# Attention loop in another order, and six of sixteen heads' exponentials taken by the scalar engine from PSUM

## What was changed

ScalarE now takes the exponential of the first six heads of a half straight from PSUM bank 0, one instruction a head, with the negated maximum as bias and the sum accumulated by the same instruction; VectorE subtracts and sums only the other ten heads, and makes the negated maxima. TensorE waits for the exponentials of a half before it writes the next half's scores. The loops of all four engines are put in another order, and routing lags by one more round: `turn_router`, `router`, `choose` and `positions` handle batch b-2, `place` and `scatter` batch b-3, in B+3 rounds where there were B+2.

```diff
--- before.py
+++ after.py
@@ -213,6 +213,7 @@
 
         mx = sb("mx", [P, 2, H])
         den = sb("den", [P, 2, H])
+        nmx = sb("nmx", [P, 2, SH])
         rden = sb("rden", [P, 4, H])
 
         top = sb("top", [P, 2, 8])
@@ -566,18 +567,19 @@
             def body(r):
                 if r.shift(2).valid:
                     keys(r.shift(2))
+                if r.shift(1).valid:
+                    values(r.shift(1))
+                if r.shift(-3).valid:
+                    scatter(r.shift(-3))
+                if r.shift(3).valid:
+                    scales1(r.shift(3))
+                if r.shift(1).valid:
+                    normalise(r.shift(1), 0)
                 if r.shift(-1).valid:
                     scales_of(r.shift(-1), ln2, rs2, ap2, mv2, vare2, rstd2, nmean2, nmr2)
                 if r.shift(1).valid:
-                    values(r.shift(1))
-                    normalise(r.shift(1), 0)
-                if r.shift(-2).valid:
-                    scatter(r.shift(-2))
-                if r.shift(3).valid:
-                    scales1(r.shift(3))
-                if r.shift(1).valid:
                     normalise(r.shift(1), 1)
-            for n in range(B + 2):
+            for n in range(B + 3):
                 body(Round(0, n, B))
             gp.wait_ge(tan.sem, 2)
             gp.wait_ge(ld["bias"], 64)
@@ -754,6 +756,7 @@
                 p = r if t else r.shift(-1)
                 if p.valid:
                     pe.wait_ge(ms.sem, ms.at(p, 2 if t else 4))
+                    pe.wait_ge(ex.sem, ex.at(p, 1 if t else 2))
                 for n, (c, g, lo, hi, bank, at) in enumerate(((0, 0, 0, 4, 0, 0), (0, 1, 0, 4, 1, 0), (1, 0, 2, 4, 2, 0),
                                                               (1, 0, 0, 2, 0, 4), (1, 1, 0, 2, 1, 4), (1, 1, 2, 4, 2, 2))):
                     rows = slice(g * KG * DH, (g + 1) * KG * DH)
@@ -841,41 +844,40 @@
                 ins.then_inc(pLOC.sem, 1)
 
             def body(r):
-                b, n, n2, p = r, r.shift(1), r.shift(2), r.shift(-1)
+                b, n, n2, p, pp = r, r.shift(1), r.shift(2), r.shift(-1), r.shift(-2)
                 if n.valid:
                     scores(n, 0)
                 if b.valid:
                     turn(b, 0, 0)
                     turn(b, 0, 1)
-                if p.valid:
-                    project(p)
+                if pp.valid:
+                    turn_router(pp)
                 if b.valid:
                     turn(b, 0, 2)
                 if n2.valid:
                     turn_in(n2)
+                if p.valid:
+                    project(p)
                 if n.valid:
                     scores(n, 1)
                 if b.valid:
                     turn(b, 1, 0)
                     turn(b, 1, 1)
-                if r.shift(-2).valid:
-                    positions(r.shift(-2))
                 if r.n == B:
                     pe.wait_ge(ld["w1a"], 16)
                     pe.wait_ge(ld["dft"], 16)
                     pe.wait_ge(ms.sem, ms.at(p))
                     kv_time(0)
                     kv_time(1)
+                if pp.valid:
+                    router(pp)
                 if n2.valid:
                     proj(n2)
                 if b.valid:
                     turn(b, 1, 2)
-                if p.valid:
-                    turn_router(p)
-                if b.valid:
                     attend(b)
-                if p.valid:
-                    router(p)
+                if pp.valid:
+                    positions(pp)
 
             first, second = Round(0, 0, B), Round(0, 1, B)
             v0()
@@ -1139,7 +1141,11 @@
 
             def probs(r, t):
                 act.wait_ge(ms.sem, ms.at(r, 2 * t + 2))
-                v = prob[:, 2 * r.parity + t, :, 0:TC]
+                u = 2 * r.parity + t
+                for h in range(SH):
+                    act.activation(prob[:, u, h, 0:TC], ps[:, 0, h * TC:(h + 1) * TC], ACT.Exp, bias=nmx[:, t, h:h + 1],
+                                   accum_out=den[:, t, h:h + 1])
+                v = prob[:, u, SH:H, 0:TC]
                 act.activation(v, v, ACT.Exp).then_inc(ex.sem, 1)
 
             def copy_attended(r):
@@ -1197,34 +1203,35 @@
                                    accum_out=gsum[:, bass.ds(r.n * 2 + t, 1)]).then_inc(gx.sem, 1)
 
             def body(r):
-                b, p, n, n2, n3 = r, r.shift(-1), r.shift(1), r.shift(2), r.shift(3)
-                if p.valid:
-                    copy_attended(p)
+                b, p, n, n2, n3, pp = r, r.shift(-1), r.shift(1), r.shift(2), r.shift(3), r.shift(-2)
                 if b.valid:
                     copy_probs(b, 0, 0)
                     copy_probs(b, 0, 1)
+                if pp.valid:
+                    copy_router(pp)
+                if b.valid:
                     copy_probs(b, 0, 2)
                 if n2.valid:
                     copy_in(n2)
                 if n.valid:
                     probs(n, 0)
-                if r.shift(-2).valid:
-                    gate(r.shift(-2))
+                if n3.valid:
+                    norm1(n3)
                 if b.valid:
                     copy_probs(b, 1, 0)
                     copy_probs(b, 1, 1)
-                if p.valid:
-                    norm2(p)
                 if n2.valid:
                     copy_proj(n2)
                 if b.valid:
                     copy_probs(b, 1, 2)
                 if n.valid:
                     probs(n, 1)
+                if pp.valid:
+                    gate(pp)
                 if p.valid:
-                    copy_router(p)
-                if n3.valid:
-                    norm1(n3)
+                    norm2(p)
+                if b.valid:
+                    copy_attended(b)
             first, second = Round(0, 0, B), Round(0, 1, B)
             act.wait_ge(consts.sem, CONSTS)
             norm1(first)
@@ -1416,16 +1423,16 @@
                 if r.shift(-2).valid:
                     dv.wait_ge(pPT.sem, pPT.at(r.shift(-2), NG * (t + 1)))
                 u = 2 * r.parity + t
-                dv.tensor_tensor(prob[:, u, 0:whole * SH, 0:TC].rearrange("p (n h) k -> p n h k", h=SH), s,
-                                 mx[:, t, 0:whole * SH].rearrange("p (n h) -> p n h", h=SH)[:, :, :, None].broadcast_to([P, whole, SH, TC]),
-                                 ALU.subtract)
+                dv.tensor_scalar(nmx[:, t], mx[:, t, 0:SH], -1.0, None, ALU.mult)
+                dv.tensor_tensor(prob[:, u, SH:whole * SH, 0:TC], ps[:, 1, 0:SH * TC].rearrange("p (h k) -> p h k", h=SH),
+                                 mx[:, t, SH:whole * SH][:, :, None].broadcast_to([P, SH, TC]), ALU.subtract)
                 dv.tensor_tensor(prob[:, u, whole * SH:H, 0:TC], s4, mx[:, t, whole * SH:H][:, :, None].broadcast_to([P, n, TC]),
                                  ALU.subtract).then_inc(ms.sem, 1)
 
             def sums(r, t):
                 u = 2 * r.parity + t
                 dv.wait_ge(ex.sem, ex.at(r, t + 1))
-                dv.tensor_reduce(den[:, t], prob[:, u, :, 0:TC], AX_X, ALU.add).then_inc(dn.sem, 1)
+                dv.tensor_reduce(den[:, t, SH:H], prob[:, u, SH:H, 0:TC], AX_X, ALU.add).then_inc(dn.sem, 1)
                 dv.wait_ge(dn.sem, dn.at(r, 2 * t + 1))
                 if r.shift(-2).valid:
                     dv.wait_ge(nz.sem, nz.at(r.shift(-2), t + 1))
@@ -1494,11 +1501,15 @@
                 assert n == sl.per
 
             def body(r):
-                p, n, pp = r.shift(-1), r.shift(1), r.shift(-2)
+                p, n, pp, p3 = r.shift(-1), r.shift(1), r.shift(-2), r.shift(-3)
+                if p3.valid:
+                    place(p3, True)
                 if n.valid:
                     less_max(n, 0)
-                if pp.valid:
-                    choose(pp)
+                if p3.valid:
+                    place(p3, False)
+                if r.shift(3).valid:
+                    norm1(r.shift(3))
                 if p.valid:
                     residual1(p)
                     norm2(p)
@@ -1506,10 +1517,7 @@
                     sums(n, 0)
                     less_max(n, 1)
                 if pp.valid:
-                    place(pp, True)
-                    place(pp, False)
-                if r.shift(3).valid:
-                    norm1(r.shift(3))
+                    choose(pp)
                 if n.valid:
                     sums(n, 1)
             dv.memset(wnat[TAIL:P, IK - 1, :], 1.0).then_inc(wtail, 1)
```

## The program it belongs to

```python
Q = (layernorm(x) @ Wq.T).reshape(B, T_q, 16, 16)
K = (context @ Wk.T).reshape(B, 77, 16, 16)
V = (context @ Wv.T).reshape(B, 77, 16, 16)
scores = jnp.einsum('bqhd,bkhd->bhqk', Q, K) / sqrt(16)
attn = jax.nn.softmax(scores, axis=-1)
out = jnp.einsum('bhqk,bkhd->bqhd', attn, V).reshape(B, T_q, D)
x = x + tanh(g_xattn[0]) * (out @ Wo.T)
# router of the experts
logits = layernorm(x).reshape(S, M) @ wg
gates = jax.nn.softmax(logits, axis=-1)
mask1 = one_hot(argmax(gates), E)
locations1 = jnp.cumsum(mask1, axis=0) - 1.0    # place within the expert, in order of the rows
```

## Where the time went without the edit

| what | value |
|---|---|
| time, median of 3 runs | 488.5 us (488.05 to 488.62) |
| the profiled execution's own time | 489.45 us |
| its span | 487.5 us |
| PE / DVE / ACT / POOL busy | 410.9 / 269.7 / 203.7 / 213.7 us |
| the chain that ended last: PE / DVE / issue / POOL / ACT | 52% / 19% / 12% / 10% / 5% |
| VectorE `mx` L1413, `den` L1428: busy, mean of one | 17.4 us, 1089 ns / 22.6 us, 1415 ns |
| GpSimd normalisation L534: busy, mean of one | 36.0 us, 2251 ns |

### One profiled run, no edit

The page is one execution under the profiler, slowest core; times in us unless marked ns, Lnnn a source line. Parts: engine busy times, 40 slices in busy tenths (PEclk is TensorE's granted clock), DMA queues, the critical chain, the costliest instruction groups (busy, mean ns, idle before and its releaser), DMA issues.

```text
span 487.5 us, 6505 instructions
## 1 busy us (share of the span) xinstructions
PE 410.9 (84%) x2128; PEld 309.4 (63%) x2128; DVE 269.7 (55%) x567; ACT 203.7 (42%) x373; POOL 213.7 (44%) x327
## 2 busy tenths in 40 slices
PE   4867997798887758999999999989996999398275
PEld 3646786676675534888888888657764788133132
DVE  1367778977975243543011100258768687459885
ACT  0434655755744421522222221354422345697561
POOL 4228656767646222121111111146775675264153
PEclk9987999999997885999999999989998999699697
DMA  8499800000000002555664520230000000000013
GB/s 270 139 338 388 295 2 14 9 24 23 1 22 25 21 19 77 163 190 186 226 226 153 187 94 31 83 121 1 1 1 1 0 0 1 0 2 1 0 65 108
DMA packets 20105, 42.72 MB, mean 88 GB/s; under 512 B 2359, under 2 KB 14482, under 8 KB 17900
## 3 DMA queue, kind: packets, MB, share of 16 engines
q1 hardware_dynamic: 18188, 37.06, 22.8%
q0 software_dynamic: 1888, 5.30, 3.1%
HBM read 31.56 MB, written 11.14 MB: 88 GB/s over the span
## 4 chain that ended last, share of the span: by engine, by line
PE 52%; DVE 19%; issue 12%; POOL 10%; ACT 5%; DMA 1%; POOLq 0%; DVEq 0%; SPq 0%; ACTq 0%
PE ps L686 40%; PE ps L762 3%; PE ps L725 3%; POOL wbuf L621 3%; POOL rstd L511 2%; PE ps L788 2%; DVE pool L1419 2%; DVE den L1428 2%; DVE mx L1413 2%; DVE mx L1414 1%; DVE wbuf L1644 1%; DVE wbuf L1783 1%; DVE pool L1422 1%; DVE hmaxs L1739 1%; DMA w0b<-in_w 1%
## 5 line engine op out<-in xcount | busy, mean ns | idle before, releaser
L686 PE MATMUL ps<-dspT,wbuf 128*128 128x256 f32 x256 | 57.9, 385 | 0.0
L686 PE MATMUL ps<-wbuf,pool 128*128 128x256 f32 x256 | 56.4, 379 | 0.0
L1263 ACT ACTIVATE pool<-ps,b 128x256 f32<-128x256 f32 x64 | 26.7, 470 | 70.5 <-PE ps L686 70.5
L1173 ACT ACTIVATE xn<-x,nmr,rstd 128x256 f32<-128x256 f32 (+1 forms) x64 | 35.0, 594 | 45.7 <-POOL nmr L513 44.1
L686 PEld LDWEIGHTS ps<-dspT,wbuf 128*128 128x128 f32 x256 | 49.0, 194 | 6.9 <-issue 0.3
L686 PEld LDWEIGHTS ps<-wbuf,pool 128*128 128x128 f32 x256 | 48.6, 190 | 6.6
L1587 DVE TENSOR_TENSOR pool<-ps,b 128x512 f32<-128x512 f32 x8 | 5.5, 692 | 84.8 <-PE ps L686 84.8
L596 POOL DMA_INDIRECT expert_rows_by_token<-pool,eids x16 | 15.7, 980 | 83.1 <-DVE pool L1587 80.7
L534 POOL TENSOR_TENSOR pool<-pool,rden 128x1232 f32<-128x1232 f32 x16 | 36.0, 2251 | 11.4 <-DVE rden L1432 11.3
L506 POOL TENSOR_TENSOR nmean<-zeroc,mv 128x2 f32<-128x2 f32 x32 | 7.0, 220 | 76.9 <-DVE mv L1400 76.9
L1155 ACT COPY pool<-ps 104x512 f32<-104x512 f32 x48 | 26.5, 585 | 23.4 <-PE ps L788 23.4
(11 more groups left out here) (217 smaller groups left out, 842.4 us busy)
## 6 DMA issues: line engine op xcount, KB each, us to landing
wbuf<-in_w SPq DMA_DIRECT2D x16, 1024.0 KB, 5.0
dispatched<-pool SPq DMA_DIRECT2D x4, 514.0 KB, 9.8
dsp<-dispatched SPq DMA_DIRECT2D x8, 257.0 KB, 5.7
expert_rows_by_token<-pool SPq DMA_DIRECT2D x4, 512.0 KB, 13.6
pool<-expert_rows_by_token SPq DMA_DIRECT2D x8, 256.0 KB, 4.5
out<-x SPq DMA_DIRECT2D x8, 256.0 KB, 2.1
x<-in_x SPq DMA_DIRECT2D x1, 1536.0 KB, 8.7
w0b<-in_w SPq DMA_DIRECT2D x4, 256.0 KB, 6.6
```

The lines of the kernel that those rows point to most:

```text
L686: return pe.matmul(o, l, r, start=(k == 0), stop=(k == n - 1))
L1173: act.activation(dst(t), x[:, r.n * 2 + t, :], ACT.Identity, bias=nr[:, t:t + 1], scale=rr[:, t:t + 1]).then_inc(ap.sem, 1)
L1263: act.activation(hid[:, r.parity, f], ps[:, 2 + f // 2, (f % 2) * CAP:(f % 2 + 1) * CAP], ACT.Gelu_apprx_tanh, bias=b1[:, bass.ds(r.n * FK ...
```

## Timing with the edit

New time over old: 1.049, so slower.

The changed kernel takes 514.4 us (median of 4 runs, 508.8 to 516.7) against 488.3 us before in the same comparison: the ratio is 1.049, 95% interval 1.045 to 1.053, or 24 us more. The time is outside the range of 480 to 497 us. The profiled execution of after was its fastest, 508.8 us with a span of 507.0 us, so the profile shows 19.5 us of the loss.

The account below looks back on a forecast made before the run. The prediction took the loop to be bound by TensorE and VectorE handing over to each other. +4 us in seven rounds, +2 us in the first ones and -3.5 us at the end gave +2.5 us: 491.0 us, range 480 to 497.

Parts of the forecast that it names:

- the price of the wait: Second scores wait for the exponentials, starting 7.9 us into the round, not 6.5: +4 us over seven rounds, +2 us first.
- The size of the exponentials: ScalarE, each half: 0.3 us for one head, six 1.8 us, other ten 0.85 us; 2.65 us where it was 1.25 us.
- VectorE's saving: Subtraction and sum lose 462 of 1,232 columns, near 0.5 us each; less a 0.2 us negation, about 0.8 us a half.
- A round at full clock: Steady round: second scores at 7.9 us, PE about 10 us more, end near 18.2 us; 0.6 us longer than before.
- The clock: TensorE in the loop: the sum has no term for a lower clock behind the new waits.
- The start of the loop: First rounds, which were shorter than the steady ones: +2 us.
- The order: TensorE's turn of the router no longer waits for VectorE's place ahead of the last product: about 0.9 us a round saved.
- The drain: End of the loop: much of TensorE's 4.4 us idle for VectorE goes, last norm waits for a router: about -3.5 us net.
- The strongest way to the other side: ScalarE's copies leave room, rounds fall to about 16.7 us, bound by VectorE, end shortened: 480 us; faster was given 0.40.

Follow-up runs that it names:

- the order alone: New loop order without the new exponentials: one long exponential a half from SBUF, no wait of TensorE for exponentials, against the kernel before: 493.8 us, ratio 1.012.
- the mended order: New loop order without the new exponentials or their wait, ScalarE's normalisation of batch b+3 back at its round's end, against the kernel before: 477.7 us, ratio 0.977.

## Afterwards

### Why the prediction was wrong

The main cause of the loss is the wait that the change gives TensorE: it may not write the next half's scores over PSUM bank 0 before ScalarE has finished the half's exponentials. TensorE stood 23.4 us in that wait, nine times; before, it had waited at this place for 4.6 us in all, for VectorE. When the six heads' exponentials, still single instructions with accumulated sums, read SBUF and the wait was gone, the kernel took 496.6 us (1.016 times before) and not 514.4 us (1.049 times): 16 us of the 24. With the new exponentials put into the old order it took 525.1 us (1.072 times), so the exponentials bring the loss without the order too. The longer work of ScalarE by itself costs little: 496.6 us with six single exponentials against 493.8 us with one long one, a difference within the noise.

**The step that failed: the price of the wait.** The prediction saw the wait and the path that ends in it, and priced it at 6 us: 4 us over the steady rounds and 2 us in the first ones, all at full clock. By the last scores of the loop the profiled execution was 24.7 us behind: 10.8 us from the first rounds and 13.9 us from the others, where the clock fell and a second wait, of the new order's own, came in. The end of the loop gave back 3.5 us, as forecast, and the rest of the kernel 1.7 us; that makes the 19.5 us of the profile.

**The size of the exponentials: right.** The prediction put 0.3 us on one head and 2.65 us on a half. The trace has a step of 0.30 us and 0.87 to 0.92 us for the ten other heads, 2.7 us in all. The Trainium skill, in "ScalarE: Activation LUTs", section "Rules for kernel authors", budgets about 0.3 us an instruction with such a bias and 0.83 ns an element; that gives an estimate of 0.36 us for 77 columns. The length of one instruction in the trace, 0.32 to 0.39 us, agrees; the step is shorter, since the next one starts before it ends.

**VectorE's saving: half the forecast, and of little weight.** The prediction took 0.8 us off VectorE in each half. Measured are 7.6 us over sixteen halves, 0.5 us each. Subtraction and sums did fall by about 1 us a half, but the negation, put at 0.2 us, took 0.17 to 1.45 us, 8.4 us in all. The subtraction still ended 0.4 us earlier in the round at full clock, where 0.3 us were forecast.

**A round at full clock: nearly right.** The prediction had the second scores start 7.9 us into the round, PE done 10 us later and ScalarE's last work holding the round to 18.2 us. Measured were 7.6 us (79.06 to 86.67) and 10.0 us (86.67 to 96.68): a round of 17.6 us, as before. But the order alone brings such a round to 15.4 to 15.6 us, so even here the exponentials cost 2 us, most of it the wait of 1.69 us.

**The clock: a term that the sum left out.** The sum priced every matmul at full speed. In the first rounds, the twelve score matmuls behind each wait of 3.4 to 5.5 us took 2.81 us and not 1.63 us, the lower of TensorE's two clocks, 1.2 and not 2.4 GHz. In the steady rounds the wait was 1.6 to 2.3 us; after three of these waits (scores at 104.25, 145.10 and 165.92) the scores still ran at full clock and the transposes behind them at half, after the other three (at 69.67, 86.67 and 125.73) no matmul up to the next round did. Before, the clock stayed at 1.00 from 60 to 140 us; after, the stretches of 20 us from 100 us on show 0.83, 1.00, 0.83 and 0.74, and rounds that cost 17.3 to 17.6 us cost 19.5 to 21.3 us. The last three full rounds gave 9.4 us of the loss where the forecast had 0.6 us a round; the first of them fell to the clock and to the normalisation told of below, the second to the normalisation alone, the third to the clock. With useless matmuls in the waits the kernel took 508.7 us (1.041 times before), 3.8 us less, although they overran the waits; so the clock has a part, and by this run its price is some 4 us or more, though the intervals of the two kernels lie close together. The Trainium skill, in "TensorE: Matmul & The Clock Gate", section "HAM oscillation — how this bites in real kernels", describes a loop in which every turn waits for a transfer and the next turn starts at half clock. The three waits of the first rounds agree with that; the steady rounds, with their shorter waits, ran in part at half clock in two of the last three.

**The start of the loop: mis-sized five times over.** The prediction gave it +2 us; it measured +10.8 us, by the scores of the third batch. In the filling of the pipeline there is little other work between one half's scores and the next, so most of the way through VectorE's maximum and ScalarE's 2.7 us is bare: waits of 3.7, 5.5 and 3.4 us, each followed by matmuls at half clock. The prediction gave these rounds hardly more than the steady ones. With the normalisation told of next out of the way in both kernels, the third batch's scores start at 61.6 us with the exponentials from PSUM and at 50.5 us without, so the exponentials account for 11 us of the start.

**The order: a coupling that was not seen.** The prediction took the new order for a gain of 0.9 us a round on TensorE. It did not look at what each engine's queue now holds ahead of what TensorE needs. The normalisation of batch b+3 had moved on ScalarE from the end of the round to ahead of the copies of the second half's transposes. It waits for GpSimd, whose statistics stand behind keys, values and, from the fourth round, the scatter. With the new order but without the exponentials from PSUM, TensorE waited 3.4 to 4.1 us for those copies in three rounds, and the kernel took 493.8 us; with that one call moved back to the end it took 477.7 us (0.977 times before), 11 us less than before the change. In the changed kernel the same move gave 3 us (509.7 us, 1.042 times), hardly beyond the noise: the rounds that the exponentials lengthen hide most of the other wait. So the two causes don't add up: 32 us for the exponentials less the 11 us that the mended order is worth make 21 us, and the misplaced normalisation adds 3 us.

**The drain: right, by the trace.** The forecast had -3.5 us for the end of the loop, because TensorE would no longer stand idle 4.4 us for VectorE ahead of the router's transposes. Between the last scores and the last scatter the changed kernel makes up 3.5 us, and TensorE's waits for VectorE at those transposes fall from 9.0 us in the whole loop to 0.4 us. That the sum came out to the tenth is partly luck: in both kernels the last batches ran in part at half clock, which the forecast didn't weigh.

**The strongest way to the other side** was that ScalarE's copies leave room and the rounds fall to 16.7 us. Without the wait, and with the normalisation last, they do fall, to 15.3 to 16.5 us. With the wait the shortest one in the changed kernel took 16.9 us and the others 17.6 us and more.

What stays open: how the 16 us between the exponentials from SBUF with no wait and those from PSUM divide into the wait itself, the clock behind it and the 0.05 us more that an exponential from PSUM, with its bias, takes. The useless matmuls only show that the clock has a part. A wait for the six exponentials of bank 0 alone, about 0.9 us shorter, wasn't tried.

### What to carry to other kernels

Before an engine is let read PSUM in place, look at who writes that bank next: saving a copy or a subtraction in SBUF keeps the bank busy for the reader's whole work, and the writer's wait can cost many times what was saved (here 7.6 us of VectorE's busy time against 32 us of the kernel's, with the order mended in both). Where TensorE sets the pace, price a new wait twice: the idle time, and the matmuls behind it, should they run at half the clock; and price the filling of the pipeline by itself, where little covers the wait (10.8 us here, with three waits). When a loop's order is changed, list for every engine what stands ahead of the piece that the slowest engine waits for, and what that in turn waits for; one misplaced normalisation hid an order that was worth 11 us.

### What the runs showed of the hardware

- Six exponentials of 128x77 with an accumulated sum follow each other every 0.30 us when they read PSUM with a bias for each row, and every 0.25 us when they read SBUF without one; which of the two differences counts was not tested. The read of the accumulator (0.19 to 0.28 us) overlaps the next one's start.
- The same program was granted different clocks, and its time went with them. The changed kernel took 508.8, 513.1 and 515.7 us at a mean granted clock of 0.904, 0.895 and 0.883; the order alone took 489.2 us at 0.928 and 493.8 to 494.4 us at 0.905 to 0.915. With the mended order, whose clock stays at 1.00 from 60 to 160 us, all four runs had 0.920 and lie within 1.2 us. In which rounds the clock of the unprofiled runs fell is not known.
- VectorE's negation of 128x6 took 0.17 us when no GpSimd instruction ran beside it, and five of its eight longest ended within 0.03 us of the end of GpSimd's normalisation. The longest, with the GpSimd instruction (ends at 109.89 and 109.86 us):

```profile
108.44 1.45 DVE L1426 TENSOR_SCALAR nmx<-mx 128x6 f32<-128x6 f32 x1
```

```profile
107.61 2.25 POOL L535 TENSOR_TENSOR pool<-pool,rden 128x1232 f32<-128x1232 f32 x1
```

- A matmul of 256 f32 columns shows as two records and takes 0.45 us for both at full clock (ten took 4.48 us).
